# Mixture-of-experts stage of one core: the optional rows of each expert switched in three pieces, with a 64-row shared tile that is always computed

**Profile.** One profiled execution on the slowest core, in us unless ns is written; L12 is line 12 of the kernel. 1 busy time (PEld: TensorE's weight loads), 2 busy tenths in 40 slices (PEclk: granted clock), 3 DMA queues, 4 the chain that ended last, 5 costly groups with the idle time before them and its releaser, 6 DMA issues.

```text
span 2103.3 us, 29967 instructions
## 1 busy us (share of the span) xinstructions
PE 1992.1 (95%) x11470; PEld 1771.8 (84%) x11470; DVE 979.8 (47%) x2301; ACT 703.7 (33%) x1800; POOL 465.3 (22%) x537
## 2 busy tenths in 40 slices
PE   4799999999849999999999999999999999999997
PEld 4688888888549998989898899988998899988896
DVE  5678888887566342334133422422243353334221
ACT  3566776666323232123112311321132142123110
POOL 2445556545411101011001110101101021011100
PEclk9899999999969999999999999999999999999999
DMA  6111323120234143125013410421143153133111
GB/s 183 39 53 52 85 86 86 52 68 27 80 127 132 30 135 72 14 70 151 16 15 89 133 30 15 131 76 30 27 138 72 16 159 77 15 80 101 30 16 16
DMA packets 96189, 148.43 MB, mean 71 GB/s; under 512 B 8480, under 2 KB 49968, under 8 KB 96032
## 3 DMA queue, kind: packets, MB, share of 16 engines
q1 hardware_dynamic: 80288, 109.41, 16.6%
q0 software_dynamic: 15744, 36.71, 9.7%
HBM read 110.70 MB, written 35.39 MB: 69 GB/s over the span
## 4 chain that ended last, share of the span: by engine, by line
PE 69%; DVE 1%; issue 1%; POOL 0%; POOLq 0%; ACT 0%; DVEq 0%
PE psH L1655 34%; PE psY L1655 33%; PE psX L1669 1%; PE psI L1711 1%; DVE w_lo L1128 0%; PE psI L1701 0%; POOL out_dram L1465 0%; POOLq L1385 0%; DVE hT_lo L1633 0%; PE psI L1717 0%; DVE moves L1523 0%; DVE onehot L1531 0%; ACT hT_hi L1490 0%; DVE psH L1607 0%; DVE ys L1575 0%
## 5 line engine op out<-in xcount | busy, mean ns | idle before, releaser
L1633 DVE SCALAR_TENSOR_TENSOR hT_lo<-psH,hT_hi 128x384 fp32r<-128x384 f32 (+1 forms) x384 | 209.8, 546 | 932.0 <-ACT hT_hi L1490 932.0
L1490 ACT ACTIVATE hT_hi<-psH 128x384 fp32r<-128x384 f32 (+1 forms) x384 | 185.4, 483 | 1120.9 <-PE psH L1655 1120.9
L1655 PE MATMUL psH<-xgT_hi,w_hi 128*128 128x384 f32 (+2 forms) x1536 | 486.1, 316 | 9.1 <-issue 8.4
L1655 PE MATMUL psH<-xgT_hi,w_lo 128*128 128x384 f32 (+2 forms) x1536 | 485.4, 316 | 2.5 <-issue 2.5
L1655 PE MATMUL psH<-xgT_lo,w_hi 128*128 128x384 f32 (+2 forms) x1536 | 484.0, 315 | 2.4 <-issue 2.4
L1655 PE MATMUL psY<-w_hi,hT_hi 128*128 128x512 f32 (+1 forms) x1002 | 403.3, 402 | 0.0
L1655 PE MATMUL psY<-w_hi,hT_lo 128*128 128x512 f32 (+1 forms) x1002 | 395.4, 395 | 0.5 <-issue 0.5
L1655 PE MATMUL psY<-w_lo,hT_hi 128*128 128x512 f32 (+1 forms) x1002 | 394.7, 394 | 0.6 <-issue 0.6
L1655 PEld LDWEIGHTS psH<-xgT_hi,w_hi 128*128 128x128 f32 x1536 | 291.9, 190 | 33.1 <-issue 15.7
L1655 PEld LDWEIGHTS psH<-xgT_lo,w_hi 128*128 128x128 f32 x1536 | 292.0, 190 | 18.2 <-issue 2.7
L1655 PEld LDWEIGHTS psH<-xgT_hi,w_lo 128*128 128x128 f32 x1536 | 291.8, 190 | 2.7 <-issue 2.7
(11 more groups left out here) (206 smaller groups left out, 2680.0 us busy)
## 6 DMA issues: line engine op xcount, KB each, us to landing
stage<-in_L_ffn_W_dram SPq DMA_DIRECT2D x128, 512.0 KB, 4.4
x_sb<-in_x_dram SPq DMA_DIRECT2D x8, 896.0 KB, 6.0
x_res<-in_x_dram SPq DMA_DIRECT2D x8, 896.0 KB, 5.6
out_dram<-x_res SPq DMA_DIRECT2D x8, 896.0 KB, 4.8
xn_rows<-xn SPq DMA_DIRECT2D x8, 896.0 KB, 4.8
c_sb<-in_ctx_dram SPq DMA_DIRECT2D x8, 384.0 KB, 6.5
c_sb<-in_ctx_dram SPq DMA_DIRECT2D x32, 96.0 KB, 5.9
out_dram<-zrow SPq DMA_DIRECT2D x9, 256.0 KB, 3.6
```

Of the source, the lines that this page charges most:

```text
L1490: nc.scalar.activation(hT[0][:, f % 2, 0:m], psH[f % 2][:, 0:m], ACT.Relu).then_inc(h_hi, 1)
L1633: nc.vector.scalar_tensor_tensor(out=hT[1][:, f % 2, 0:m], in0=psH[f % 2][:, 0:m], scalar=0.0, in1=f32(hT[0][:, f % 2, 0:m]), op0=ALU.max, ...
L1655: mm = nc.tensor.matmul(out, stationary(a, c), moving(b, c), start=first and c == chunks[0] and j == 0, stop=last and c == chunks[-1] and ...
```

**Timings so far.**

- time, median of 3 runs: 2107.2 us (2106.37 to 2109.09)
- the profiled execution's own time: 2105.0 us
- its span: 2103.3 us
- TensorE matmul busy: 1992.1 us, 95% of the span
- VectorE, ScalarE, GpSimd busy: 979.8, 703.7, 465.3 us
- mean granted TensorE clock: 0.977
- chain of waits, TensorE `psH` and `psY` of the experts: 34% and 33% of the span
- first expert matmul of the first block: 618 us from the start

**Computes.**

```python
x = x + _L0_xattn_ref(_layernorm(x), ctx_768, mask, W_q, W_k, W_v, W_o, b_o)   # x: (16, 224, 512) f32
...
def _L0_ffn_ref(x, Wr, W1, W2):      # of the layer-normed x; W1: (8, 512, 2048), W2: (8, 2048, 512)
    xf = x.reshape(t, D)                                     # t = 3584
    probs = softmax(xf @ Wr)                                 # 8 experts
    topk_probs, topk_experts = top_k(probs, 2)
    cap = ceil(t * 2 * 1.25 / 8)                             # 1120
    y = zeros_like(xf)
    for e in range(8):
        mask = topk_experts == e
        gate = sum(where(mask, topk_probs, 0), axis=-1)
        vals, idx = top_k(where(any(mask, axis=-1), gate, -inf), cap)
        g = where(isfinite(vals), vals, 0)
        y = y.at[idx].add(g[:, None] * (relu(xf[idx] @ W1[e]) @ W2[e]))
    return y
```

**Patch.** The slots of an expert are placed anew. Each expert always computes 832 slots: six full tiles and a half tile of 64, which is the third tile of its first block. Three extras are switched independently, by the expert's count in steps of 32: 64 slots (the other half of that tile), 96 slots (the third tile of block 1) and 128 slots (the third tile of block 2). They are combined to the smallest sum that holds the count: nothing up to 832, 64 up to 896, 96 up to 928, 128 up to 960, 160 up to 992, 192 up to 1024, 224 up to 1056, and 288 beyond. VectorE shifts the slot numbers over the extras that are off.

Where the other half of the shared tile is off, `psH` of block 0 has 320 columns. ScalarE and VectorE write the high and the low part of the 64 hidden columns side by side into a tile `hP` of 128 columns, and TensorE computes this tile of `psY` with two matmuls in place of three (`hP` against the high and against the low part of the weights). Rows 0 to 63 then hold the products of the high part, rows 64 to 127 those of the low part (with one product, lo·lo, that was left out before), and both are scaled with the same gates and added to the same rows of the output by two scatters, the second after the first has landed. `hidden` of the next block's piece 0 and `output` of piece 15 stand inside the branch for block 0. VectorE's work ahead of the first block is put in another order: the slots of expert 0 are placed first, and the first weight pieces and the first transposed rows are split ahead of the gates.

```diff
@@ -1242,11 +1250,18 @@
             then(nc.vector.tensor_reduce(over[:, 0:1], ps[0:1, 0:E], AX.X, ALU.max))
             then(nc.vector.tensor_scalar(over[:, 1:2], over[:, 0:1], float(CAP) + 0.5, None, ALU.is_gt))
             then(nc.vector.tensor_copy(T["flag"][:], over[:, 1:2]))
+            dve.wait_ge(tables, 2 + sum(len(when) for when in WHEN))
+            then(nc.vector.tensor_copy(steps[:], steps_i[:]))
+            then(nc.vector.tensor_tensor(over_step[:], ps[0:R, 0:E].unsqueeze(2).to_broadcast([R, E, LEVELS]),
+                                         steps[:].unsqueeze(1).to_broadcast([R, E, LEVELS]), ALU.is_gt))
             for k in range(NBLK):
-
-                m = nc.vector.tensor_scalar(more[:, :, k], ps[0:1, 0:E], TILES[k][-1] * 128 + 0.5, None, ALU.is_gt)
+                m = nc.vector.tensor_tensor(signed[:, k], over_step[:], signs[:, k, :].unsqueeze(1).to_broadcast([R, E, LEVELS]), ALU.mult)
             then(m)
-            nc.vector.tensor_copy(T["more"][:], more[:].rearrange("p e k -> p (e k)"))
+            then(nc.vector.tensor_reduce(extra[:], signed[:], AX.X, ALU.add))
+            nc.vector.tensor_scalar(T["alone"][:], extra[:, SHARED, :], -1.0, 1.0, ALU.mult, ALU.add)
+            nc.vector.tensor_scalar(T["skip"][:, 0, :], extra[:, SHARED, :], -float(PART), float(PART), ALU.mult, ALU.add)
+            nc.vector.tensor_scalar(T["skip"][:, 1, :], extra[:, NBLK - 1, :], -128.0, 128.0, ALU.mult, ALU.add)
+            nc.vector.tensor_copy(T["more"][:].rearrange("p (e k) -> p k e", k=NBLK), extra[0:1])
...
@@ -1366,11 +1381,20 @@
 
 
 
-TILES = ((0, 1, 8), (2, 3, 7), (4, 5, 6))
+TILES = ((0, 1, 6), (2, 3, 8), (4, 5, 7))
+SHARED = 0
+PART = 64
+ALWAYS = 6 * 128 + PART
+LEVEL = 32
+LEVELS = 8
+
+WHEN = (((0, 1.0), (2, -1.0), (4, 1.0), (6, -1.0), (7, 1.0)),
+        ((2, 1.0), (3, -1.0), (4, 1.0), (5, -1.0), (6, 1.0)),
+        ((3, 1.0), (4, -1.0), (5, 1.0)))
 NBLOCKS = E * NBLK
 GROUP = 4
 GROUPS = NT // GROUP
-SLOT_STEPS = 4
+SLOT_STEPS = 6
 EVEN = CAPT + 1
...
@@ -1420,6 +1446,10 @@
         def cols(k):
             return sum(tile_rows(k, t) for t in range(BLK))
 
+        def scatters(n):
+
+            return 16 * (BLK * n + (n + NBLK - 1 - SHARED) // NBLK)
+
         def refresh(n, f):
 
             e, k = divmod(n, NBLK)
...
@@ -1462,9 +1492,16 @@
                 for t in range(BLK):
                     m, c = tile_rows(k, t), TILES[k][t]
                     pool.wait_ge(y_done, BLK * n + t + 1)
+                    shared = k == SHARED and t == BLK - 1
+                    m = PART if shared else m
                     nc.gpsimd.indirect_dma_start(
                         out=A["out"], out_offset=bass.IndirectOffsetOnAxis(ap=sid[e % 2][0:m, c:c + 1].bitcast(U32), axis=0),
                         in_=ys[0:m, t, :], in_offset=None, compute_op=ALU.add).then_inc(scattered, 16)
+                    if shared:
+                        pool.wait_ge(scattered, scatters(n) + 16 * BLK)
+                        nc.gpsimd.indirect_dma_start(
+                            out=A["out"], out_offset=bass.IndirectOffsetOnAxis(ap=sid[e % 2][0:PART, CAPT:CAPT + 1].bitcast(U32), axis=0),
+                            in_=ys[PART:2 * PART, t, :], in_offset=None, compute_op=ALU.add).then_inc(scattered, 16)
 
             gather(0)
             gather(1)
...
-            exponentials(act, nc, T, shifted, exped)
             for c in range(DCH):
                 split_x(0, c)
+            exponentials(act, nc, T, shifted, exped)
             for n in range(NBLOCKS):
-                m = cols(n % NBLK)
+                m, k = cols(n % NBLK), n % NBLK
                 for f in range(FCH):
                     act.wait_ge(h_mm, FCH * n + f + 1)
-                    nc.scalar.activation(hT[0][:, f % 2, 0:m], psH[f % 2][:, 0:m], ACT.Relu).then_inc(h_hi, 1)
+                    h = nc.scalar.activation(hT[0][:, f % 2, 0:m], psH[f % 2][:, 0:m], ACT.Relu)
+                    if k == SHARED:
+                        h = nc.scalar.activation(hP[:, f % 2, 0:PART], psH[f % 2][:, 256:256 + PART], ACT.Relu)
+                    h.then_inc(h_hi, 1)
                     c = turned(n, f)
                     if c is not None:
                         split_x(n + 1, c)
...
                 if e >= 2:
 
-                    dve.wait_ge(scattered, 16 * CAPT * (e - 1))
+                    dve.wait_ge(scattered, scatters(NBLK * (e - 1)))
                 then(nc.vector.tensor_copy(slot[:], psI[:, 128:128 + CAPT * 4].rearrange("p (a v) -> p a v", v=4)), 1)
                 if e:
                     nc.vector.tensor_copy(gid[e % 2][:], slot[:, :, 0]).then_inc(ids_ready, 1)
+                both = TILES[SHARED][-1]
+                then(nc.vector.tensor_scalar(again[PART:128, :], slot[0:PART, both, :], T["alone"][0:PART, e:e + 1], None, ALU.mult), 2)
+                then(nc.vector.tensor_tensor(slot[PART:128, both, :], slot[PART:128, both, :], again[PART:128, :], ALU.add), 3)
                 nc.vector.tensor_tensor(gate[e % 2][:], slot[:, :, 1], slot[:, :, 2], ALU.add)
-                then(nc.vector.tensor_tensor(gsum[:, 0, :], slot[:, :, 3], T["dump"][:], ALU.mult), 2)
-                then(nc.vector.tensor_tensor(gsum[:, 1, :], T["dump"][:], gsum[:, 0, :], ALU.subtract), 3)
-                then(nc.vector.tensor_tensor(gsum[:, 2, :], gsum[:, 1, :], slot[:, :, 0], ALU.add), 4)
-                nc.vector.tensor_copy(sid[e % 2][:], gsum[:, 2, :])
+                then(nc.vector.tensor_tensor(gsum[:, 0, :], slot[:, :, 3], T["dump"][:], ALU.mult), 4)
+                then(nc.vector.tensor_tensor(gsum[:, 1, :], T["dump"][:], gsum[:, 0, :], ALU.subtract), 5)
+                then(nc.vector.tensor_tensor(gsum[:, 2, :], gsum[:, 1, :], slot[:, :, 0], ALU.add), 6)
+                nc.vector.tensor_copy(sid[e % 2][:, 0:CAPT], gsum[:, 2, :])
+                nc.vector.tensor_copy(sid[e % 2][0:PART, CAPT:CAPT + 1], gsum[PART:128, 2, both:both + 1])
 
             def y_out(n):
                 e, k = divmod(n, NBLK)
                 dve.wait_ge(y_mm, FCH * (n + 1))
                 if n:
-                    dve.wait_ge(scattered, 16 * BLK * n)
+                    dve.wait_ge(scattered, scatters(n))
                 for t in range(BLK):
                     m, c = tile_rows(k, t), TILES[k][t]
                     nc.vector.tensor_scalar(ys[0:m, t, :], psY[t][0:m, :], gate[e % 2][0:m, c:c + 1], None, ALU.mult).then_inc(y_done, 1)
...
@@ -1595,17 +1639,32 @@
                 ins.then_inc(prep, 1)
                 dve.wait_ge(prep, ready[0])
 
+            def place(those):
+
+                tile, moved, moved_i = T["slot_tile"][:, those, :], T["moved"][:, those, :], T["moved_i"][:, those, :]
+                for hole, start in enumerate((ALWAYS + 0.5, 7 * 128 + 0.5)):
+                    then(nc.vector.scalar_tensor_tensor(out=moved, in0=tile, scalar=start, in1=T["skip"][:, hole, those].unsqueeze(2).to_broadcast(
+                                                            [R, those.stop - those.start, NT]), op0=ALU.is_gt, op1=ALU.mult))
+                    then(nc.vector.tensor_tensor(tile, tile, moved, ALU.add))
+                then(nc.vector.tensor_scalar(moved_i, tile, -1.0, None, ALU.add))
+                then(nc.vector.tensor_scalar(moved_i, moved_i, 127, None, ALU.bitwise_and))
+                then(nc.vector.tensor_copy(T["slot_row"][:, those, :], moved_i))
+                then(nc.vector.scalar_tensor_tensor(out=tile, in0=tile, scalar=-1.0, in1=T["slot_row"][:, those, :],
+                                                    op0=ALU.add, op1=ALU.subtract))
+
             pos = psI[0:R, 0:E * NT].rearrange("p (e t) -> p e t", e=E)
             then(nc.vector.scalar_tensor_tensor(out=T["slot_tile"][:], in0=pos, scalar=1.0, in1=T["keep"][:], op0=ALU.add, op1=ALU.mult))
-            then(nc.vector.tensor_scalar(T["pos_i"], T["slot_tile"][:], -1.0, None, ALU.add))
-            then(nc.vector.tensor_scalar(T["row_i"], T["pos_i"], 127, None, ALU.bitwise_and))
-            then(nc.vector.tensor_copy(T["slot_row"][:], T["row_i"]))
-            then(nc.vector.scalar_tensor_tensor(out=flat(T["slot_tile"][:]), in0=flat(T["slot_tile"][:]), scalar=-1.0,
-                                                in1=flat(T["slot_row"][:]), op0=ALU.add, op1=ALU.subtract))
+            place(slice(0, 1))
             early_slots()
+            place(slice(1, E))
             for bank in (*psH, psY[BLK - 1]):
                 s = nc.vector.memset(bank[:], 0.0)
             s.then_inc(cleared, 1)
+            for pair in range(EARLY):
+                for j in range(PIECES):
+                    split_pair_lo(nc.vector, T, 0, pair, j)
+            for c in range(DCH):
+                split_x(0, c)
             gate_steps = [0]
 
             def then_gate(ins):
@@ -1620,18 +1679,17 @@
             nc.vector.tensor_copy(T["vals"][:, :, :, 1], f32(T["gate_hi"]))
```

(104 more changed lines are left out.)

**Estimate beforehand.** The prediction took TensorE, never resting in the experts, as the bound. Gains and losses by expert count summed to about -22 us, with the start cancelling and other engines' added work hidden, giving 2085 us, range 2065 to 2101 us.

**Outcome.** New time over old: 0.983, so faster.

| | before | after |
|---|---|---|
| time, median | 2108.1 us (4 runs, 2106.4 to 2109.9) | 2072.3 us (4 runs, 2070.4 to 2076.3) |
| ratio | | 0.983, 95% interval 0.9815 to 0.985 |
| span of the profiled execution | 2103.3 us | 2069.5 us |
| `psY` matmuls of full tiles, in each of the three products | 1002 | 921, and 96 pairs for the packed half tile |

The change made the kernel 35.9 us faster. The two profiled executions differ by 33.8 us.

The account below looks back on a forecast made before the run.

Parts of the forecast that it names:

- What bounds the stage: In the experts TensorE never rests; psH and psY follow one behind the other, 1.37 us a piece per tile of 128.
- The added work: In the experts, additional work of ScalarE, VectorE and GpSimd (hP, second scatter) lies under TensorE's; no size given.
- The price of a piece: Shared half tile in first blocks: 64 columns (0.34 us) plus two 0.23 us matmuls, 0.80 us a piece, about 12 us per expert.
- The classes of the experts: Counts spread evenly within classes: +12 us for one expert, -4 each for two, -6 each for three, -4 each for two.
- The strongest way to slower: Expert counts at the upper ends of their classes, nothing offsetting the 12 us always paid: 2119 us; slower had chance 0.05.
- The start: Ahead of the first block, the new order and the longer slot placing roughly cancel.

**Why the prediction was right in its range, with a middle 13 us too slow.**

**The main cause.** The kernel is 36 us faster because TensorE computes fewer slots. From the first expert block on it waits for other engines under 1 us in all, before and after, and a piece of 12 `psH` and 9 `psY` matmuls takes 4.18 us against 2.82 us with a tile less. Two experts dropped from 7 tiles to the base of 6.5, and two from 8 tiles to the base and 96 slots. One of 1025 to 1056 tokens leaves 64 slots out, and one small expert pays the half tile for nothing. The ends of the experts show it one by one: the first expert, at most 832 tokens, is done at 782 instead of 792 us, the last one takes 152 instead of 162 us, the two of 897 to 928 tokens take 182 and 176 instead of 190 and 188 us, the small expert 160 instead of 152. With the extras switched in the old nested way, and all else of the change kept, the kernel took 2112.7 us, 4 more than before the change (2108.1). Of the 40 us lost some 30 are slots; by its slots alone that kernel should still gain 4 us on the one before (8 for each of two experts, less 12 for the small one), and longer waits without a releaser took them, 24.3 us in its trace against 14.5. So nearly all of the gain hangs on the independent switching. With the shared tile always whole the kernel took 2139.8 us: the switching in turn hangs on the half tile.

**What bounds the stage: right.** The forecast put TensorE alone on the path, with `psH` behind `psY` and no wait between. That held for waits on other engines; the trace of before had 14.5 us of waits without a releaser in this stage, for which the forecast had no term (below). The added work of VectorE (25 us), ScalarE (15 us) and the second scatter of GpSimd shows in no wait of TensorE after the change.

**The price of a piece: right.** The forecast took 0.80 us a piece for the half tile and 12 us for each expert. The chain of waits has 1.75 us for `psH` with 320 columns and 0.45 us for the two packed matmuls, together 0.77 us a piece more than two tiles. The packing is part of this price: with three unpacked matmuls for the half tile the chain had 2.07 us for `psY` instead of 1.84, and the kernel took 2085.0 us. A whole tile at 1.36 us a piece stayed as it was.

**The classes of the experts: right as far as they were read, missed within them.** Out of the block ends the forecast found one expert up to 768 tokens, two in 769 to 896, three in 897 to 1024 and two above. Where in its class each one lies the trace of before couldn't show, and an even spread was assumed: -4 us each for the two light ones, -6 each for the three middle ones, -4 each for the two heavy ones, +12 for the small one, -22 together. The branches taken after the change give, at the forecast's own prices, -8 twice for the light ones, -11 twice and 0 for the middle ones, -8 and 0 for the heavy ones, and +12 for the small one: -34 us against -22. This is the term that was mis-sized, and it accounts for 12 of the 13 us by which the middle of the forecast was too slow. Most of it, 8 us, lies in the two light experts, both of which were below 833. That all eight counts fell in the wide range was covered; where they fell was chance.

**The strongest way to slower didn't come**: all counts at the upper ends of their classes would have left only the small expert's 12 us. It was true of two of the seven other experts.

**The start: right to 2 us, as a sum of two larger ones.** The new order of VectorE's first work and the longer placing of the slots were put down as about zero together. Counted from VectorE's first step of slot placing the first `psH` came 25.8 us later before and 24.2 us later after. With the old order put back alone it came 29.4 us later, and the kernel took 2081.8 us: the order saved 5 us, the longer placing took between 3 and 4 back.

**What had no term: TensorE's waits without a releaser.** From the first expert block on they add up to 14.5 us in the trace of before and 18.8 us in that of after, so 4 us of what the tiles gave went there. They decide little between these two kernels. When the nested steps were put back, which by the count of matmuls costs 30 us and measured 40, there were 24.3 us of them instead of 18.8. The windows of 10 us behind the first block lacked 14 instead of 7 us of clock (1.00 less the granted clock, times the window's length); the two cover what the count left open.

**What stays open** is why these waits change from one kernel to the next, and so 5 to 10 us of any comparison here. With three unpacked matmuls for the half tile the chain shows the expected 0.23 us more a piece, which makes 22 us, and the kernel was only 13 us slower: its trace has 3.3 us less of these waits and about 2 us less of lost clock than that of the changed kernel, without a reason found. With the old order at the start the runs lay 13 us apart, and why wasn't found either.

**What to carry to other kernels.**

Where one engine never waits, a change of granularity is priced from the chain of waits at two sizes, and then the data decide: here the price of the half tile was right to 4% and the placing of eight counts moved the sum by 12 us. Before such a change, read or count the sizes that occur and not only the branch that each one took; two or three optional pieces of unlike size, switched independently, gave what a finer base tile alone didn't (by slots the half tile with nested steps gave 4 of 34 us, and nothing of it was left in the time). A third tile of 64 rows whose high and low parts share one stationary operand of 128 columns takes two matmuls instead of three, 0.45 against 0.69 us a piece.

**What the runs showed of the hardware that was not expected.**

**A data-dependent branch can stop TensorE for 5 us, and which branch follows which decides it.** In all traces of the changed kernel and its variants with the full side first, a gap of 4.4 to 5.3 us stands where a full first block (it ends by jumping over the short side) is followed by a short second block (it begins by jumping over the full side), and gaps over 4 us stand nowhere else: one in the changed kernel, three with the nested steps, four with the shared tile always whole. Shorter ones, up to 3.9 us, stand behind single branches, as the 3.6 us in the changed kernel where the whole second block of the fifth expert ends. In windows of 5 to 6 us around the long gaps the instruction queue moves two packets of 16 KB each. The queue in the 5 us around the changed kernel's gap, and in 7 us without any gap (730 to 737 us; packets, MB, share of the 16 DMA engines):

```profile
q8 instruction: 2, 0.03, 4.4%
```

```profile
q8 instruction: 2, 0.03, 2.0%
```

So the packets fit a wait for instructions, but don't prove it alone. In the first block of an expert the change moved the 12 matmuls of the next piece 0 and the last output into the branch, so that no matmul stands between two branches there; that this makes the long gap is argued and was not tried. With the sides exchanged, on the kernel with nested steps, the long gaps were gone, and 22 gaps of up to 2.35 us stood mostly behind short blocks and at the entries of full ones, 24.7 instead of 23.9 us in all. The Trainium skill, in "Runtime: NRT & Kernel Launch", section "Instruction fetch mechanics", says that a taken branch whose target isn't already in the sequencer's buffer has to wait until a page of instructions has been brought by DMA. The traces agree with it as far as they show: a gap at the branches, no releaser, and packets of the instruction queue within it; that the missing instructions held the engine is inferred.

**The clock falls behind such a gap.** After the 4.5 us of rest, 12 `psH` matmuls of 256 columns took 2.93 us and the usual 1.43 us a few pieces later, a ratio of 2.05, which is 1.2 against 2.4 GHz. The granted clock in the 4 us ahead of the gap was 1.00, and in the 5 us behind it 0.50 (window, its length, busy time with counts, granted clock, DMA):

```profile
846.00:850.00 4.00, 4.00 (x23) 3.62 (x21) 0.53 (x1) 0.47 (x1) 0.00 (x0) 1.00 0.02 4
855.00:860.00 5.00, 5.00 (x18) 4.52 (x19) 0.92 (x2) 0.46 (x1) 1.66 (x2) 0.50 0.72 101
```

The 4.5 us thus cost 7.2 us (4.52, and 5.49 less 2.82). The Trainium skill, in "TensorE: Matmul & The Clock Gate", section "Part 1: The HAM clock gate (the "warmup" mystery)", describes a gate that halves the clock when the array has been idle and opens again under load; the two windows above agree.

**Fewer stationary columns did not make a matmul cheaper.** With 64 stationary columns the weight load was shown as 134 to 135 ns instead of 188, but three matmuls of 512 columns behind six others of full tiles still took 0.68 us, against 0.69 for a full tile.
